# A cross-attention and mixture-of-experts kernel: maxima rows copied by ScalarE, entry loads put later, and the f16 high parts of queries and keys made by ScalarE instead of VectorE

## Chip, cores and metric

One core of one Trainium2 chip. The time is the device time of one launch in microseconds (us); for the kernel before, the median of 3 runs is 543.68 us.

## What is computed

Four sequences (batches) of 512 tokens with 256 features, each with a context of 512 rows. First a gated cross-attention with 16 heads of 16 features, then a gated mixture of 8 experts of which each token takes 2:

```
q = einsum(layernorm(x), Wq) + bq;  k = einsum(ctx, Wk) + bk;  v = einsum(ctx, Wv) + bv
attn = softmax(q k^T / sqrt(16));   x = x + tanh(g_xattn) * (concat(attn v) @ Wo.T + bo)
h = layernorm(x);  logits = h @ gate;  two largest logits -> softmax -> weights
x = x + tanh(g_ffn) * sum over the two experts of weight * (silu(h w0_e) * (h w1_e)) @ wo_e
```

## The kernel before, in words

All engine programs are written out by hand, and each engine does its own instructions strictly in order; semaphores connect them.

**Slots.** The attention runs in 64 slots: 4 batches (`b`) of 4 groups of 4 heads (`g`, numbered through as `q = 4 b + g`, 0 to 15), and for each group 4 slots, one for each 128 keys. A slot is on PE (TensorE) two rounds of score matmuls (`scores`, L1214, into the two halves of the PSUM tensor `SC`), on ACT (ScalarE) two exponentials of 128 x 1024 (L682), and on PE the weighting of the values (`weigh`, L1228, into `PV`). PE does the scores for slot s+1 during slot s; a round of scores waits for the exponential two rounds back.

**Units.** Everything else of the attention is cut into *units*, each of which fills one of the three PSUM banks of `WB` (name: work banks) by PE and is emptied by DVE (VectorE) or ACT. `place(when, ...)` gives every unit a time in slots; sorted, this is the table `order`, in which PE fills and the others empty. PE's unit n first waits until unit n-3 is emptied (`emptied`). The kinds that matter here:

- `k` and `q`: two per batch each, projections of keys and queries (L1142). DVE empties one with two instructions: the f16 high part, projection plus bias (L977), and the f16 low part, what is left of the f32 value (L978). Both go to `nat`; SyncE's queue (SP) then copies them by 12 DMAs per group into the stacked operands `KS` and `QS` (`stack`, L377).
- `max`: 16 per group, a 128 x 512 matmul of queries with keys (L1157); DVE reduces it to its row maximum (L992). They run 3.5 to 7.5 slots ahead of the group's scores.
- `mt`: one per group, the maxima turned by PE into rows (L1163) that DVE scales into `mrow`, a part of `small` (L1004 in batch 0, L1000 later). SP's `maxima` then puts them by two DMAs into row 48 of `QS` (L390). Rows 48 to 63 of `KS` hold -256, so the scores come out with their maximum already subtracted. The first scores of a group wait for these DMAs (`s_mrow`). Because the `max` matmuls contract over 64 rows, from batch 1 on they meet the maximum of the batch before in row 48, and L1000 adds it back.
- `xt`, `v`, `ot`, `at`, `wo`, `xt2`, `gate`, `rank`: the turned rows, values, turned outputs, output projection, router input, logits and ranks. `xt`, `at`, `xt2` are emptied by ACT (L641), the rest by DVE.

**ACT's other work** in the attention: 24 parts of the expert weights, two instructions of 1.06 us each (`high_part`, L652 and L654; POOL, GpSimd, then subtracts, L511), one copy of the group's output (L628), and a few roots and exponentials of the router.

**Lists for the experts.** When the batches' tokens are ranked, POOL writes (token, weight) entries to a table in DRAM by indirect DMAs (`place_early_choice`, L531). SP loads the entries of a tile of 128 rows from there (`load_entries`, L418): those of the first 8 tiles in `first_entries`, of the next 8 in `next_entries`. POOL then gathers the tiles' rows (`gather`, L554), PE turns them (`turn_tile`, L1259), and the 39 tiles run through the experts; ACT scales the output (L712) and POOL adds it to `out` by an indirect DMA (L596).

SP and POOL get their jobs from lists sorted by a time in slots, for instance:

```
jobs.append((rank_slot(1) + 8.2, 4, first_entries, B - 1, 0))
jobs.append((placed_slot(q) if q else -4.2, 1, maxima, b, g))
```

`rank_slot(1)` is 44.8; `placed_slot(q)` is 4 q - 2.9, so 53.1 for group 14 and 57.1 for group 15. Before the first slot stands a *prelude*: the projections of batch 0, the 16 maxima of group 0 and 10 of group 1, and the row statistics (`stats`, L738 to L745) of the last batch, which DVE does right after it has emptied the `mt` of group 0.

Of the kernel before, what the change touches and what calls it, by code (L numbers as in the profile page):

```python
# [9 lines left out]
ALU = mybir.AluOpType  # L10
ACT = mybir.ActivationFunctionType
# [4 lines left out]
WSCALE = 16.0  # L16
PACE = 9
MSCALE = 256.0


def program(nc, x, ctxT, g_xattn, g_ffn, wq, bq, wk, bk, wv, bv, woT, bo, gate, w0, w1, wo, out):
    TOKENS, D = x.shape
    B, _, S = ctxT.shape
# [5 lines left out]
    G = 4  # L29
    NG = H // G  # L30
    VW = DH + 1
    KS_ROWS = 3 * DH
# [11 lines left out]
    NX = 4  # L44
# [6 lines left out]
    with ExitStack() as ctx:  # L51
# [6 lines left out]
        def sem(name):  # L58
            return ctx.enter_context(nc.semaphore(name))
# [7 lines left out]
        bq_s = sb("bq_s", [P, 2, 2], F32)  # L67
# [12 lines left out]
        nat = sb("nat", [P, 2, 2, 2, S], F16)  # L80
# [5 lines left out]
        mrow = small[0:G, :].rearrange("j (g s) -> j g s", g=NG)  # L86
# [67 lines left out]
        NB = 3  # L154
        WB = psum("WB", [P, NB, 512])
# [17 lines left out]
        s_ctx = sem("context_loaded")  # L173
        s_ident = sem("identity_made")
        s_vone = sem("value_ones_set")
        s_qpad = sem("query_rows_padded")
        s_kpad = sem("key_rows_padded")
        s_wscale = sem("key_and_query_weights_scaled")
# [6 lines left out]
        s_fill = sem("work_bank_filled")  # L185
        s_free = sem("work_bank_emptied_by_vector")
        s_copied = sem("work_bank_emptied_by_scalar")
        s_dve = sem("vector_step_done")
        s_pool = sem("pool_step_done")
        s_stack = [sem(f"group{g}_stacked") for g in range(NG)]  # L190
        s_mrow = [sem(f"group{g}_maxima_placed") for g in range(NG)]
# [67 lines left out]
        def rank_slot(b):  # L259
            return gate_slot(b) + (1.1 if b == B - 1 else 1.5)  # L260
# [9 lines left out]
        def placed_slot(q):  # L270

            return max_slots(q)[1] + (0.6 if q else 0.01)
# [40 lines left out]

        def copied(unit):

            return unit[0] in ("xt", "at", "xt2")

        turn = {u: len([v for v in order[:n] if copied(v) == copied(u)]) for n, u in enumerate(order)}

        def emptied(eng, *unit):  # L320
# [26 lines left out]
        def _(sp):  # L347
# [90 lines left out]
            for b in range(B):  # L438
                jobs.append((input_slot(b), 2, store_rows, b, 0))
                jobs.append((projected_slot(b) + 0.8, 3, store_base, b, 0))  # L440
                for g in range(NG):
# [3 lines left out]
                    jobs.append((when, 0.5, stack_queries, b, g))  # L445

                    jobs.append((placed_slot(q) if q else -4.2, 1, maxima, b, g))
            jobs.append((rank_slot(1) + 8.2, 4, first_entries, B - 1, 0))
            jobs.append((rank_slot(B - 2) + 4, 4, next_entries, B - 1, 0))
            for _, _, job, b, g in sorted(jobs, key=lambda j: (j[0], j[1], j[3], j[4])):  # L450
                job(b, g)
# [13 lines left out]
        def _(pool):  # L465
# [109 lines left out]
            for b in range(B):  # L575
# [3 lines left out]
                if b < B - 1:  # L579
                    for n in range(2 * TT):  # L580
                        jobs.append((rank_slot(b) + (0.3 + 0.01 * n if b == B - 2 else 0.7 + 0.9 * n), 3, place_early_choice, 2 * TT * b + n))
            jobs.append((rank_slot(1) + 10, 4, first_gathers, NX))
            for _, _, job, arg in sorted(jobs, key=lambda j: j[0:2]):
                job(arg)

# [37 lines left out]
        def _(act):  # L623
# [14 lines left out]
            def copy_unit(u):  # L638

                act.wait_ge(s_fill, number[u] + 1)  # L640
                nc.scalar.activation(turned[:, u[2], :], WB[:, (number[u] % NB if number[u] < LATE else 0), :], ACT.Copy).then_inc(s_copied, 1)  # L641

            def copy_units(units):
                for u in units:
                    if copied(u):
                        copy_unit(u)

            def high_part(n):
# [12 lines left out]
            def first_deviation(lo, hi):  # L661
                act.wait_ge(s_stats, hi // TT)
                nc.scalar.activation(sd[:, lo:hi], nw[:, 0, lo:hi], ACT.Sqrt).then_inc(s_sqrt, 1)
# [1 line left out]
            scale_weights(1, s_wk)  # L665
            first_deviation(0, TT)
            scale_weights(0, s_wq)
            copy_units(first_units)
            act.wait_ge(s_small, 16 * 4)
            nc.scalar.activation(tg[:, :], gains[:, :], ACT.Tanh).then_inc(s_tanh, 1)  # L670
            first_deviation(TT, TILES)
            act.wait_ge(s_zero, 16 * 3)
            parts = {high_slot(n): n for n in range(3 * NE)}
# [53 lines left out]
        def _(dve):  # L727
            steps = [0]

            def step(ins):  # L730

                steps[0] += 1
                ins.then_inc(s_dve, 1)
                dve.wait_ge(s_dve, steps[0])
# [180 lines left out]
            normalise(0, s_xn, 0)  # L915
            normalise(0, s_xn, 1)
            dve.wait_ge(s_qkbias, 16 * 2)
            step(nc.vector.tensor_scalar(bq_s[:, :, :], bq_s[:, :, :], WSCALE, None, ALU.mult))

            def empty_entries():  # L920
                dve.wait_ge(s_slotno, 1)
# [9 lines left out]
            def finish(n):  # L931
# [38 lines left out]
                if kind in "qk":  # L970
# [3 lines left out]

                            dve.wait_ge(s_stack[g], 16 * 12 * b)
                    high, low = nat[:, t, 0, c, :], nat[:, t, 1, c, :]
                    step(nc.vector.tensor_scalar(high, src, bq_s[:, t, c:c + 1], None, ALU.add))  # L977
                    last = nc.vector.scalar_tensor_tensor(out=low, in0=src, scalar=bq_s[:, t, c:c + 1], in1=high,  # L978
                                                          op0=ALU.add, op1=ALU.subtract)
                elif kind == "v":  # L980
# [9 lines left out]
                elif kind == "max":  # L990
                    _, _, g, tt, j = u
                    last = nc.vector.reduce_max(mx[:, g % 2, tt, (j % 2) * 2 + j // 2:(j % 2) * 2 + j // 2 + 1],  # L992
                                                src, AX_X)
                elif kind == "mt":
                    g = u[2]
                    if b:
                        dve.wait_ge(s_mrow[g], 32 * b)
                    if b:

                        last = nc.vector.scalar_tensor_tensor(out=mrow[:, g, :], in0=src[0:G, :],  # L1000
                                                              scalar=1.0 / MSCALE, in1=mrow[:, g, :],
                                                              op0=ALU.mult, op1=ALU.add)
                    else:
                        last = nc.vector.tensor_scalar(mrow[:, g, :], src[0:G, :], 1.0 / MSCALE, None, ALU.mult)  # L1004
                elif kind == "ot":
                    g = u[2]
                    o = src.rearrange("p (t j w) -> p t j w", t=TT, j=G)
# [101 lines left out]
        def _(pe):  # L1109
# [8 lines left out]
            def unit(u):  # L1118
# [32 lines left out]
                elif kind == "max":  # L1151
# [1 line left out]
                    if (tt, j) == (0, 0):  # L1153
                        pe.wait_ge(s_stack[g], 16 * 12 * (b + 1))
                    r, pair = j % 2, 2 * g + j // 2
                    head = slice(64 * r, 64 * (r + 1))
                    last = nc.tensor.matmul(dst, QS[head, pair, P * tt:P * (tt + 1)],  # L1157
                                            KS[head, pair, :], start=True, stop=True)
                elif kind == "mt":
# [203 lines left out]
```

## Time and profile before

| | |
|---|---|
| median of 3 runs | 543.68 us (543.03 to 545.16) |
| the profiled execution: its own time | 544.08 us |
| its span | 542.3 us |
| prelude | to about 53 us |
| attention | about 53 to 334 us |
| experts (39 tiles) | 334 to 542 us |
| busy in the span | PE 460.4, DVE 390.5, ACT 258.3, POOL 225.8 us |

PE's busy time counts modelled ends of pipelined matmuls, and includes stretches at half clock; a share near 85% doesn't mean that PE is at its limit. In rows of the timeline the first number is the start in us, the second the duration of the merged piece, and the bracket tells how long the engine was idle before it and what ended that.

### The profile page before, as it was taken

How to read it: one execution, taken by the hardware profiler on the slowest of the kernel's cores; microseconds unless marked ns; L12 is line 12 of the kernel's file. 1: busy time of each engine (PE TensorE's matmuls, PEld its weight loads, DVE VectorE, ACT ScalarE, POOL GpSimd, SP SyncE). 2: the span in 40 equal slices, each digit the busy share in tenths (PEclk: the TensorE clock that was granted, in tenths of full speed). 3: DMA queues.
4: the chain of work that ended last, by engine and by line, in shares of the span. 5: the costliest groups of instructions: out<-in, count | busy, mean ns of one | idle time of the engine just before them, and what ended most of it. 6: DMA issues, size and time to landing. Idle time of an engine off the chain costs nothing.

```text
span 542.3 us, 9106 instructions
## 1 busy us (share of the span) xinstructions
PE 460.4 (85%) x2730; PEld 217.2 (40%) x2730; DVE 390.5 (72%) x887; ACT 258.3 (48%) x323; POOL 225.8 (42%) x186
## 2 busy tenths in 40 slices
PE   3777998889988689978898497899979999999992
PEld 1411223222334122433123132566655666666661
DVE  8789787998778888798887654676864666555551
ACT  2203676985675784876577477232311222222220
POOL 6402252442322366232345206243554666755433
PEclk9955999999989899999689889999999999999997
DMA  8423114331344141234130211234244444444322
GB/s 270 127 80 87 50 42 128 116 107 40 92 109 146 54 107 41 61 116 129 24 102 2 72 47 8 24 82 95 20 41 41 61 62 77 63 66 70 50 30 30
DMA packets 33694, 40.23 MB, mean 74 GB/s; under 512 B 12625, under 2 KB 25745, under 8 KB 33649
## 3 DMA queue, kind: packets, MB, share of 16 engines
q0 software_dynamic: 12544, 24.95, 22.2%
q1 hardware_dynamic: 21104, 14.71, 10.7%
q8 instruction: 26, 0.43, 0.4%
q14 instruction: 20, 0.16, 0.2%
HBM read 23.25 MB, written 10.02 MB: 61 GB/s over the span
## 4 chain that ended last, share of the span: by engine, by line
PE 46%; DVE 24%; issue 10%; DMA 10%; POOL 4%; SPq 2%; ACT 2%; POOLq 1%; ACTq 0%
DVE mx L992 12%; PE PV L1228 7%; PE WB L1142 6%; DMA out<-E,filled 5%; PE WB L1157 4%; PE SC L1114 4%; PE SC L1115 3%; PE SC L1116 3%; PE SC L1214 2%; PE WB L1178 2%; DVE xn L776 2%; PE WB L1168 2%; DMA entry_by_slot<-entry,slot 2%; DVE nat L977 2%; PE WB L1280 2%
## 5 line engine op out<-in xcount | busy, mean ns | idle before, releaser
L992 DVE TENSOR_REDUCE mx<-WB 128x1 f32<-128x512 f32 x256 | 161.3, 682 | 26.8 <-PE WB L1157 25.9
L682 ACT ACTIVATE E<-SC 128x1024 f32<-128x1024 f32 x128 | 125.6, 1023 | 68.3 <-PE SC L1214 67.8
L511 POOL TENSOR_TENSOR WE<-stage,WE 128x1024 f16<-128x1024 f32 x24 | 51.0, 2124 | 138.7 <-ACT stage L654 138.7
L1157 PE MATMUL WB<-KS,QS 64*128 64x512 f16 x256 | 78.5, 424 | 27.9 <-DVE mx L992 21.0
L596 POOL DMA_INDIRECT out<-E,filled x39 | 61.8, 1584 | 71.0 <-ACT E L712 39.5
L1228 PE MATMUL PV<-E,V 128*17 128x512 f32 x512 | 72.5, 640 | 1.2 <-ACT E L682 0.8
L1062 DVE CAST nat<-WB 128x256 f16<-128x256 f32 x39 | 16.5, 424 | 69.8 <-PE WB L1259 68.0
L705 ACT ACTIVATE E<-SC 128x512 f32<-128x512 f32 x39 | 23.3, 597 | 89.6 <-PE SC L1116 89.6
L1214 PE MATMUL SC<-QS,KS 64*128 64x512 f16 x256 | 58.5, 401 | 8.4 <-DMA QS<-small 6.1
L1157 PEld LDWEIGHTS WB<-KS,QS 64*128 64x128 f16 x256 | 18.0, 95 | 118.3 <-DVE mx L992 76.2
L1114 PE MATMUL SC<-WE,nat 128*128 x156 | 59.3, 380 | 3.3 <-DVE nat L1064 1.7
L1115 PE MATMUL SC<-WE,nat 128*128 x156 | 59.2, 379 | 0.0
L1116 PE MATMUL SC<-WE,nat 128*128 x156 | 59.2, 379 | 0.0
L554 POOL DMA_INDIRECT stage<-rows_by_token,filled x39 | 38.8, 994 | 25.6 <-issue 10.3
L531 POOL DMA_INDIRECT entry_by_slot<-entry,slot x32 | 31.4, 980 | 41.0 <-DVE slot L835 32.6
L1077 DVE CAST nat<-WB 128x512 f16<-128x512 f32 x39 | 26.5, 681 | 2.7 <-PE WB L1280 2.7
L1079 DVE TENSOR_TENSOR nat<-WB,nat 128x512 f16<-128x512 f32 x39 | 27.0, 692 | 1.3
L1071 DVE TENSOR_TENSOR E<-SC,E 128x512 f32<-128x512 f32 x39 | 26.5, 680 | 0.0
L1142 PE MATMUL WB<-c,w 128*128 128x512 f32 x32 | 18.2, 704 | 9.7 <-DMA c<-in_ctxT 9.0
L1114 PE MATMUL PV<-WE,nat 128*128 x96 | 26.2, 273 | 0.2 <-issue 0.2
L712 ACT ACTIVATE E<-PV,filled 128x256 f32<-128x256 f32 x24 | 11.3, 472 | 31.5 <-PE PV L1116 30.1
L1115 PE MATMUL PV<-WE,nat 128*128 x96 | 26.2, 273 | 0.0
(151 smaller groups left out, 719.9 us busy)
## 6 DMA issues: line engine op xcount, KB each, us to landing
stage<-in_w POOLq DMA_DIRECT2D x16, 512.0 KB, 4.2
stage<-in_wo POOLq DMA_DIRECT2D x8, 512.0 KB, 4.4
KS<-nat SPq DMA_DIRECT2D x96, 32.0 KB, 2.3
QS<-nat SPq DMA_DIRECT2D x96, 32.0 KB, 2.0
c<-in_ctxT POOLq DMA_DIRECT2D x4, 512.0 KB, 5.9
out<-X SPq DMA_DIRECT2D x4, 512.0 KB, 3.5
rows_by_token<-xn SPq DMA_DIRECT2D x4, 512.0 KB, 4.4
X<-in_x SPq DMA_DIRECT2D x1, 1536.0 KB, 10.9
```

The source lines that it names most:

```text
L511: nc.gpsimd.tensor_tensor(WE[:, e, 2 * m + 1, :], part_stage(n), WE[:, e, 2 * m, :], ALU.subtract).then_inc(s_wsplit, 1)
L554: pool.indirect_dma_start(xg[:, i % NX, :], None, (rows_d[0:KNOWN - S, :] if i < BEGIN else rows_d[0:KNOWN, :] if i < FIRST else rows_d[:, ...
L596: pool.indirect_dma_start((out[0:KNOWN - S, :] if i < BEGIN else out[0:KNOWN, :] if i < FIRST else out[:, :]), bass.IndirectOffsetOnAxis(f ...
L682: nc.scalar.activation(E[:, n % 4, :, :], SC[:, n % 2, :, :], ACT.Exp, scale=SCORE_SCALE).then_inc(s_exp, 1)
L992: last = nc.vector.reduce_max(mx[:, g % 2, tt, (j % 2) * 2 + j // 2:(j % 2) * 2 + j // 2 + 1], src, AX_X)
L1114: nc.tensor.matmul(dst, sh, mh, start=first, stop=False)
L1115: nc.tensor.matmul(dst, sh, ml, start=False, stop=False)
L1116: return nc.tensor.matmul(dst, sl, mh, start=False, stop=last)
L1142: last = nc.tensor.matmul(dst, w32[:, t, k, P * c:P * (c + 1)], rows[:, k, :], start=(k == 0), stop=(k == KD - 1))
L1157: last = nc.tensor.matmul(dst, QS[head, pair, P * tt:P * (tt + 1)], KS[head, pair, :], start=True, stop=True)
L1214: last = nc.tensor.matmul(SC[:, n % 2, r, :], KS[head, 2 * g + pp, P * st:P * (st + 1)], QS[head, 2 * g + pp, :], start=True, stop=True)
L1228: last = nc.tensor.matmul(PV[32 * j:32 * j + VW, :], V[:, b % 2, st, G * g + j, :], E[:, (2 * s + j // 2) % 4, j % 2, :], start=(st == 0), ...
```

## The change

1. `mt` becomes a unit that ACT empties (a plain scaled copy, 4 x 512). The previous maximum isn't added any more: the `max` matmuls contract over 48 rows instead of 64.
2. ACT makes the high part of each `q` and `k` unit (`Identity` with a bias operand); DVE waits for it (`s_high`) and makes the low part.
3. `first_entries` moves on SP from slot 53.0 to 57.15, behind the maxima of groups 14 and 15. `first_gathers` moves in POOL's list from 54.8 to 59.0.
4. In the prelude, ACT does the copy of group 0's maxima after the `Tanh` and ahead of the second root.

```
-            return unit[0] in ("xt", "at", "xt2")
+            return unit[0] in ("xt", "at", "xt2", "mt")
...
-            jobs.append((rank_slot(1) + 8.2, 4, first_entries, B - 1, 0))
+            jobs.append((placed_slot(NG * B - 1) + 0.05, 4, first_entries, B - 1, 0))
...
-            jobs.append((rank_slot(1) + 10, 4, first_gathers, NX))
+            jobs.append((rank_slot(B - 2) + 0.2, 4, first_gathers, NX))
...
+                if u[0] == "mt":
+                    if u[1]:
+                        act.wait_ge(s_mrow[u[2]], 32 * u[1])
+                    nc.scalar.activation(mrow[:, u[2], :], WB[0:G, number[u] % NB, :], ACT.Copy,
+                                         scale=1.0 / MSCALE).then_inc(s_copied, 1)
+                    return
...
+            def high_unit(u):
+
+                t, b, c = "qk".index(u[0]), u[1], u[2]
+                if b == 0 and (t, c) == (1, 0):
+                    act.wait_ge(s_bqk, 1)
+                if b and (t, c) == (1, 0):
+                    for g in range(NG):
+
+                        act.wait_ge(s_stack[g], 16 * 12 * b)
+                act.wait_ge(s_fill, number[u] + 1)
+                nc.scalar.activation(nat[:, t, 0, c, :], WB[:, number[u] % NB, :], ACT.Identity,
+                                     bias=bq_s[:, t, c:c + 1]).then_inc(s_high, 1)
...
-            copy_units(first_units)
+            copy_units([u for u in first_units if u[0] != "mt"])
             act.wait_ge(s_small, 16 * 4)
             nc.scalar.activation(tg[:, :], gains[:, :], ACT.Tanh).then_inc(s_tanh, 1)
+            copy_units([u for u in first_units if u[0] == "mt"])
             first_deviation(TT, TILES)
...
-                    step(nc.vector.tensor_scalar(high, src, bq_s[:, t, c:c + 1], None, ALU.add))
+                    dve.wait_ge(s_high, high_turn[u] + 1)
...
-                elif kind == "mt":
...
-                        last = nc.vector.tensor_scalar(mrow[:, g, :], src[0:G, :], 1.0 / MSCALE, None, ALU.mult)
...
-                    head = slice(64 * r, 64 * (r + 1))
+                    head = slice(64 * r, 64 * r + KS_ROWS)
```

The order of PE's and of POOL's instructions stays what it was. Three places show what moves. First SP's queue, from the stacking of batch 3's last group on; `QS<-small` is `maxima`, `filled<-entry_by_slot` is one load of entries, of which `first_entries` makes eight. Before:

```order
L377 DMA KS<-nat 16x1024 x6
L377 DMA QS<-nat 16x1024 x6
L390 DMA QS<-small 1x2x512 x2
L415 TENSOR_LOAD small
L415 ISA x2
L418 ISA
L418 DMA filled<-entry_by_slot 128x2
...
L390 DMA QS<-small 1x2x512 x2
L410 DMA out<-X 128x4x256
L396 DMA rows_by_token<-xn 128x4x256
```

And with the change:

```order
L380 DMA KS<-nat 16x1024 x6
L380 DMA QS<-nat 16x1024 x6
L393 DMA QS<-small 1x2x512 x4
L413 DMA out<-X 128x4x256
L399 DMA rows_by_token<-xn 128x4x256
L393 DMA QS<-small 1x2x512 x2
L418 TENSOR_LOAD small
L418 ISA x2
L421 ISA
L421 DMA filled<-entry_by_slot 128x2
```

The eight loads have gone behind the maxima DMAs of group 14 (the second half of the x4), two stores, and the maxima DMAs of group 15.

Second, DVE in the prelude, from the maxima of group 0 on (`small` is the `mt` of group 0). Before:

```order
L992 TENSOR_REDUCE mx<-WB 128x1 x16
L1004 TENSOR_SCALAR small<-WB 4x512
L738 BN_STATS st<-X 128x6 x4
L743 BN_AGGR mv<-st 128x2 x4
L745 TENSOR_SCALAR nw<-mv 128x4
L928 TENSOR_SCALAR bo_b<-bo_b,tg 128x256
L992 TENSOR_REDUCE mx<-WB 128x1 x6
```

And with the change:

```order
L1018 TENSOR_REDUCE mx<-WB 128x1 x16
L763 BN_STATS st<-X 128x6 x4
L768 BN_AGGR mv<-st 128x2 x4
L770 TENSOR_SCALAR nw<-mv 128x4
L954 TENSOR_SCALAR bo_b<-bo_b,tg 128x256
L1018 TENSOR_REDUCE mx<-WB 128x1 x6
```

The statistics now follow the last reduction directly.

Third, ACT where batch 1's keys and queries are projected, in slots 1 to 5 (`nat` a high part, `E` exponentials, `WE` and `stage` a part of the weights, `OT` the group's output). Before:

```order
L682 ACTIVATE E<-SC 128x1024 x4
L652 ACTIVATE WE<-stage 128x1024
L654 ACTIVATE stage<-stage 128x1024
L682 ACTIVATE E<-SC 128x1024 x2
L628 ACTIVATE OT<-PV 128x512
```

And with the change:

```order
L707 ACTIVATE E<-SC 128x1024 x2
L662 ACTIVATE nat<-WB,bq_s 128x512
L707 ACTIVATE E<-SC 128x1024
L662 ACTIVATE nat<-WB,bq_s 128x512
L707 ACTIVATE E<-SC 128x1024
L676 ACTIVATE WE<-stage 128x1024
L678 ACTIVATE stage<-stage 128x1024
L662 ACTIVATE nat<-WB,bq_s 128x512
L707 ACTIVATE E<-SC 128x1024 x2
L631 ACTIVATE OT<-PV 128x512
L662 ACTIVATE nat<-WB,bq_s 128x512
```

The four high parts stand between the exponentials, each at the place at which PE fills its unit.

## Rows read from the trace of the kernel before

**Rows 1.** Busy time by stretch: start:end, length, PE, PEld, DVE, ACT, POOL, PEclk, DMA

```profile
250.00:300.00 50.00, 42.38 (x258) 13.76 (x254) 41.05 (x115) 34.06 (x40) 20.81 (x16) 0.86 0.19 49
450.00:500.00 50.00, 50.00 (x332) 33.24 (x330) 29.98 (x56) 11.78 (x22) 32.00 (x25) 1.00 0.42 66
```

**Rows 2.** Waits from 60 to 330 us: who waited for whom, us in total, times, longest

```profile
ACT E L682 <- PE SC L1214: 66.5, 45, 6.6
PE WB L1157 <- DVE mx L992: 16.8, 31, 1.8
PE SC L1214 <- DMA QS<-small: 6.1, 1, 6.1
PE SC L1214 <- ACT E L682: 2.2, 4, 1.0
```

**Rows 3.** Timeline, 299 to 315 us: SP, PE and DVE about the longest wait

```profile
299.68 8.56 SPq L418 DMA_DIRECT2D filled<-entry_by_slot  x8
306.75 0.72 DVE L776 TENSOR_SCALAR xn<-X,mv,rstd 128x256 f32<-128x256 f32 x2
308.29 1.26 SPq L390 DMA_DIRECT2D QS<-small  x2
310.62 0.61 PE L1214 MATMUL SC<-QS,KS 64*128 64x512 f16 x2 [6.06 <-DMA QS<-small]
312.01 1.11 PE L1183 MATMUL WB<-ident,xn 128*128 128x128 f32 x4
313.05 1.81 PE L1228 MATMUL PV<-E,V 128*17 128x512 f32 x8
314.80 0.39 PE L1157 MATMUL WB<-KS,QS 64*128 64x512 f16 x2
315.12 0.66 PE L1183 MATMUL WB<-ident,xn 128*128 128x128 f32 x4
```

**Rows 4.** Timeline, 37 to 46 us: the prelude after group 0's maxima

```profile
38.69 0.68 DVE L1004 TENSOR_SCALAR small<-WB 4x512 f16<-4x512 f32 x1 [1.19 <-PE WB L1163]
39.30 1.38 DVE L738 BATCH_NORM_STATS2 st<-X 128x6 f32<-128x256 f32 x4
```

**Rows 5.** Timeline, 205 to 209 us: one key unit of batch 3

```profile
207.85 0.75 DVE L977 TENSOR_SCALAR nat<-WB,bq_s 128x512 f16<-128x512 f32 x1 [0.89 <-PE WB L1142]
208.18 1.02 ACT L682 ACTIVATE E<-SC 128x1024 f32<-128x1024 f32 x1 [2.59 <-PE SC L1214]
```

**Rows 6.** Groups of instructions: count, busy us, mean ns of one, idle before

```profile
L641 ACT ACTIVATE turned<-WB 128x512 f32<-128x512 f32 x16 | 9.5, 597 | 6.4 <-PE WB L1183 5.4 <-PE WB L1172 0.7
L712 ACT ACTIVATE E<-PV,filled 128x256 f32<-128x256 f32 x24 | 11.3, 472 | 31.5 <-PE PV L1116 30.1
L682 ACT ACTIVATE E<-SC 128x1024 f32<-128x1024 f32 x128 | 125.6, 1023 | 68.3 <-PE SC L1214 67.8
```

**Rows 7.** Timeline, 104 to 108 us: the maxima rows of group 4

```profile
104.65 3.75 ACT L682 ACTIVATE E<-SC 128x1024 f32<-128x1024 f32 x4
107.02 0.66 PE L1168 MATMUL WB<-ident,OT 128*128 128x128 f32 x4
```

**Rows 8.** Timeline, 262 to 269 us, the router's work for batch 1: PE's wait behind it

```profile
268.12 0.39 PE L1157 MATMUL WB<-KS,QS 64*128 64x512 f16 x1 [0.79 <-DVE att L1013]
```

**Rows 9.** Timeline, 318 to 359 us: SP and POOL between attention and experts

```profile
318.57 1.18 SPq L390 DMA_DIRECT2D QS<-small  x2
334.10 0.97 POOL L531 DMA_INDIRECT entry_by_slot<-entry,slot  x1 [0.30 <-issue]
346.09 8.51 SPq L418 DMA_DIRECT2D filled<-entry_by_slot  x8
358.93 0.99 POOL L554 DMA_INDIRECT stage<-rows_by_token,filled  x1 [0.30 <-issue]
```

**Rows 10.** Busy time by stretch of 2 us, as in rows 1: around a fall of PE's clock

```profile
270.00:272.00 2.00, 0.71 (x6) 0.12 (x2) 1.87 (x6) 0.38 (x1) 1.39 (x3) 1.00 0.57 135
...
274.00:276.00 2.00, 2.00 (x12) 0.19 (x5) 0.91 (x2) 1.16 (x2) 0.00 (x0) 0.50 0.24 51
```

More of the change, by code:

```diff
@@ L175, in program @@
         s_vone = sem("value_ones_set")
+        s_bqk = sem("query_and_key_biases_scaled")
+        s_high = sem("query_and_key_high_parts_made")
         s_qpad = sem("query_rows_padded")
@@ L314, in copied @@
         def copied(unit):
-            return unit[0] in ("xt", "at", "xt2")
+            return unit[0] in ("xt", "at", "xt2", "mt")
+        high_turn = {u: len([v for v in order[:n] if v[0] in ("q", "k")]) for n, u in enumerate(order)}
         turn = {u: len([v for v in order[:n] if copied(v) == copied(u)]) for n, u in enumerate(order)}
@@ L640, in copy_unit @@
                 act.wait_ge(s_fill, number[u] + 1)
-                nc.scalar.activation(turned[:, u[2], :], WB[:, (number[u] % NB if number[u] < LATE else 0), :], ACT.Copy).then_inc(s_copied, 1)
+                if u[0] == "mt":
[4 more added lines that the diff above has]
+                    return
+                nc.scalar.activation(turned[:, u[2], :], WB[:, (number[u] % NB if number[u] < LATE else 0), :], ACT.Copy).then_inc(s_copied, 1)
+            def high_unit(u):
[8 more added lines that the diff above has]
+                                     bias=bq_s[:, t, c:c + 1]).then_inc(s_high, 1)
             def copy_units(units):
                 for u in units:
-                    if copied(u):
+                    if u[0] in ("q", "k"):
+                        high_unit(u)
+                    elif copied(u):
                         copy_unit(u)
@@ L917, in _ @@
             dve.wait_ge(s_qkbias, 16 * 2)
-            step(nc.vector.tensor_scalar(bq_s[:, :, :], bq_s[:, :, :], WSCALE, None, ALU.mult))
+            nc.vector.tensor_scalar(bq_s[:, :, :], bq_s[:, :, :], WSCALE, None, ALU.mult).then_inc(s_bqk, 1)
+            dve.wait_ge(s_bqk, 1)
             def empty_entries():
@@ L993, in finish @@
                                                 src, AX_X)
-                elif kind == "mt":
[L995 to L1003, printed above, removed]
-                        last = nc.vector.tensor_scalar(mrow[:, g, :], src[0:G, :], 1.0 / MSCALE, None, ALU.mult)
                 elif kind == "ot":
```

## The prediction

> **What bounds the kernel now.** I read the busy time by stretch first, then the waits, then the timeline at the places that the change touches. Late in the experts PE is busy all of the time, [rows 1], so that stage has its own length and hands on whatever the attention gives it. In the attention PE is busy 42.4 of 50 us with DVE at 41.1 and ACT at 34.1, [rows 1]: nobody is full, and the length comes from the ring PE - DVE - PE through three banks. The waits say the same, [rows 2]: PE waits 16.8 us in 31 pieces for DVE's reductions, 2.2 us for exponentials, and 6.1 us in one single piece for the DMA of maxima rows. ACT waits 66.5 us for scores, so it has room on average.
>
> The single piece is seen in [rows 3]. SP issues the eight entry loads from 299.68 on, 8.56 us long, and only then, at 308.29, the two DMAs with group 14's maxima. PE has nothing it may do and sits idle 6.06 us, until 310.62; DVE has finished its own work at 306.75 + 0.72 = 307.47. Then PE's turning and value matmuls take 1.11 and 1.81 us at half clock, where the same turning takes 0.66 at 315.12.
>
> **A: the entry loads moved, 5.6 us gained.** The maxima now leave SP ahead of the loads. Group 14's rows are copied near 299, so with 1.26 us of issue and some 2 us of flight (310.62 less 308.29 is 2.3) they lie in place near 302.5, two us before PE asks for them at 310.62 - 6.06 = 304.56. What is late next is the normalised row, which PE turns (L1183): DVE has it at 307.47. From there 0.66 for turning and about 1.0 for the values at full clock (1.81 at half) bring PE to the next pair of `max` matmuls at 309.2, which before started at 314.80, [rows 3]. That is 5.6. Bounds: 4.0 if the clock is at half there all the same, 6.5 if the normalised rows come earlier too.
>
> The loads don't vanish. They start after group 15's maxima (318.57 + 1.18 = 319.75), take 8.56, and land at about 330.5; POOL's eight placements of batch 2, which must wait for them, end 10.2 us later (eight at 1.27: 0.97 and 0.30 between), at 341, where they ended at 334.10 + 0.97 = 335.07, [rows 9]. SP started the next loads at 346.09, that is 11.0 after; now at 352. The first gather that needs one is at 358.93, [rows 9], and a load is there some 3 us after its issue, at 355. So 4 us are left, and the delay costs nothing; POOL's gathers ahead of that one are bound by PE's own pace. (These times are those of before; all of them move together.)
>
> **B: the prelude, 1.5 us gained.** After group 0's maxima DVE sat idle 1.19 us for PE's turned rows and then copied them in 0.68, ahead of the statistics at 39.30, [rows 4]. Now the statistics start at once: 1.19 + 0.68 = 1.87, of which I take 1.75 for the semaphores between. Behind them stands an unbroken DVE chain until the first slots. Against that, ACT now makes the second key's high part ahead of the turned rows of batch 0, which delays the queries by about 0.25. Bounds 0.5 and 1.9.
>
> **C: high parts, 0.8 us gained.** DVE's high part takes 0.75 us, but in the slots with keys and queries DVE had been idle for 0.89 waiting for PE, and the low part that follows needs the high part, [rows 5]. So an instruction leaves DVE, but not the chain: what counts is ACT's duration against DVE's. ACT is idle at that point (2.59 us before the exponential at 208.18). A 128 x 512 copy from PSUM takes ACT 597 ns. The one ACT row with a per-partition operand, L712, takes 472 for 256 columns, [rows 6]; without it 256 columns would be 384, by the slope from 512 to 1024 columns (597 and 1023 ns in the same rows), so the operand adds 88. That makes 685, and 12 units x (751 - 685) = 0.8. Bounds: 12 x (751 - 597) = 1.8 gained, and nothing. ACT's weight parts and exponentials slide by 0.3 to 1.3 us there, and each has more than that until PE asks for it.
>
> The Trainium skill, page "ScalarE: Activation LUTs", section "What ACT_TABLE_LOAD costs", gives 280 ns + 0.833 per column for an activation whose bias is such an operand: 707 ns, and the sum by it would be 0.5 here instead of 0.8. The same page's "Rules for kernel authors" wants additions on VectorE, not ScalarE, which speaks against this change; the rows of this kernel have it the other way round for f32 out of PSUM, 751 ns on DVE and 597 on ACT for the same 128 x 512 [rows 5, 6].
>
> **D: maxima rows, 0.3 us gained.** Here 0.67 us leave DVE 14 more times, 9.4 in all, but I replayed each place by hand in the timeline and found little of it on the path. In three patterns it is lost. Where a projection of keys or values stands behind it, PE is the bound. Where the turned outputs (`ot`) follow, their bank is the one that `mt` must free, and ACT comes to the copy only behind two exponentials or a weight part: at group 4 ACT runs four exponentials without a pause, the copy goes in after the second, at 104.65 + 1.88 = 106.5, and ends at 107.13, and PE's turning at 107.02 comes 0.15 later, [rows 7]; group 2 loses 0.35, groups 6 and 10 lose 0.1 each. Where DVE normalises rows next to POOL's subtraction, it waits for POOL anyway. It is kept at group 12, where DVE runs the router's work without a pause up to the wait of 0.79 us for it, [rows 8]: 0.65; perhaps half of 0.6 at group 11, and 0.1 at group 13. 0.65 + 0.3 + 0.1 - 0.7 = 0.3. Bounds: 2.0 lost, 2.5 gained. The 48 rows in place of 64 cost nothing: a pair of `max` matmuls keeps its tile of 64 rows.
>
> **The sum** is 5.6 + 1.5 + 0.8 + 0.3 = 8.2 us. Made against the profiled execution, 544.08 (span 542.3 and 1.8 around it), it gives 535.9. The median stands 0.4 below that execution, so I predict 535.5.
>
> **Rivals.**
>
> *The clock.* PE's granted clock falls to 0.50 (1.2 of 2.4 GHz) behind stretches with little for it to do: 0.71 of 2.00 us busy from 270, and half clock from 274, [rows 10]. There are such falls near 154, 185, 257, 274 and 309 us; that at 257 lasts about 10 us. They hang on how DVE's router work meets PE's. Only that of 309 is in my sum. If shorter DVE chains take away one or two more, 3 us more are gained: 532. If a fall stays at 309, and another comes, A is worth 4 and 1.5 are lost: 538.5. Chances 0.15 and 0.15.
>
> *All that leaves DVE counts.* If DVE bounds the attention throughout, 12 x 0.75 + 14 x 0.67 = 18.4 leave the path: with A and B, 544 - 25.5 = 518, and half of it 527. For it: DVE is the releaser of most of PE's waits. Against it: DVE is idle at every key and query unit. Chance 0.08.
>
> *The maxima don't become early.* ACT makes a root (`sd`) ahead of group 14's copy and waits for DVE's variances with it, to about 299. If that, or a store ahead of it on SP, holds the maxima until past 304.6, A shrinks to some 3, and the time is 538. Chance 0.07.
>
> *ACT becomes the bound (slower).* ACT gets 12 x 0.685 + 14 x 0.6 = 16.6 us. Round 100 us it is busy without a pause already, [rows 7], and a weight part of 2.1 us can stand ahead of a copy for which PE's third bank waits. If ACT is the last one at all of these places, 16.6 come onto the path against 18.4 that leave DVE without use, A + B = 7.1 gained: 544.1 + 9.5 = 553. It decides from the point at which ACT's added work on the path exceeds 7.1, that is at 11 or more of the 26 places; the trace shows ACT idle for over 2 us at the keys and queries, and PE's waits for it are 2.2 us in all. Chance 0.04.
>
> **How the numbers follow.** My forecast has 0.51 of the chance. Range: from the bounds of C and D and the clock, 531 to 539.5; this leaves out most of the DVE case, ACT as the bound, and the far ends. A measurement here can tell 0.5% (2.7 us) from no change. Faster by more needs 541.0 or less: all but the slower rival and an unlucky mix of bounds (A at 4, D at 2.0 lost, B at 0.5), 0.91. Within 0.5%: 0.06. Slower: 0.03.
>
> **What would show it.** Right: no wait of PE for `QS<-small` over 1 us; the eight loads after both maxima issues; PE full from the first tile on, with no wait at tile 8; DVE's statistics directly at 37.6 and the first scores 1.5 earlier; high parts of 0.68 us on ACT, the low part about 0.07 earlier after PE's projection than before; DVE's busy time less by 20, but the attention from the first slot to slot 55 shorter by only about 1. Wrong: that stretch shorter by 5 or more (DVE or clock), waits of PE for ACT's `small` or `E` of over 5 us in sum (ACT), or a wait of PE for gathered rows before tile 12.

## The result: 2.8 us faster instead of 8.2, and the profile after

| | before | changed |
|---|---|---|
| median of 20 runs each | 544.57 us | 541.14 us (538.64 to 544.33) |
| ratio | | 0.9949, 95% interval 0.9935 to 0.9963 |
| the profiled execution, own time / span | 544.08 / 542.3 us | 539.18 / 537.5 us |
| busy DVE / ACT | 390.5 / 258.3 us | 371.1 / 275.2 us |

By the ratio 2.8 us are gained (2.0 to 3.5). The change was measured twice more, each time beside other kernels on one chip: 0.9924 (0.9895 to 0.9952) and 0.9935 (0.9909 to 0.9961). DVE lost 19.4 us of work and ACT got 16.9, close to the forecast; the time is not where I put it.

The changed kernel by stretch (columns as in [rows 1]) and its waits from 60 to 330 us (as in [rows 2]):

```profile
250.00:300.00 50.00, 40.73 (x252) 12.94 (x252) 40.50 (x115) 36.49 (x44) 20.81 (x16) 0.90 0.18 50
450.00:500.00 50.00, 50.00 (x331) 33.28 (x330) 29.98 (x56) 11.78 (x22) 31.04 (x24) 1.00 0.40 64
```

```profile
ACT E L707 <- PE SC L1229: 30.0, 35, 2.5
DVE nat L1004 <- ACT nat L662: 20.2, 12, 2.1
PE WB L1172 <- DVE mx L1018: 15.9, 28, 1.8
```

The wait for `QS<-small` is gone, and PE waits for DVE's reductions about as much as before (15.9 us against 16.8). Although DVE has less to do, the attention is no shorter ahead of the old stall. From the first exponential to the first of slot 55 it took 253.4 us before and 253.9, 254.6 and 255.0 in the three traced executions of the changed kernel; I had forecast about 1 us less. Of the 20.2 us that DVE now waits for high parts, 10.5 are the projections' time, during which it was idle before as well:

```profile
DVE nat L977 <- PE WB L1142: 10.5, 12, 1.3
```

The rest is the time of the high parts themselves. DVE made them before (12 of 0.75 us) and now waits while ACT makes them.

The place of the stall, timeline of the changed kernel (SP, ACT, DVE, PE), and below it the stretches around it:

```profile
297.59 1.16 SPq L393 DMA_DIRECT2D QS<-small  x2
298.88 3.77 ACT L707 ACTIVATE E<-SC 128x1024 f32<-128x1024 f32 x4
304.74 0.39 PE L1172 MATMUL WB<-KS,QS 48*128 48x512 f16 x1 [1.74 <-DVE mx L1018]
305.20 0.73 DVE L801 TENSOR_SCALAR xn<-X,mv,rstd 128x256 f32<-128x256 f32 x2
306.07 1.00 PE L1198 MATMUL WB<-ident,xn 128*128 128x128 f32 x4 [0.73 <-DVE xn L801]
307.00 1.91 PE L1243 MATMUL PV<-E,V 128*17 128x512 f32 x8
308.84 0.61 PE L1172 MATMUL WB<-KS,QS 48*128 48x512 f16 x2
315.61 2.66 SPq L421 DMA_DIRECT2D filled<-entry_by_slot  x3
```

```profile
304.00:306.00 2.00, 0.60 (x3) 0.11 (x3) 2.00 (x6) 0.62 (x1) 0.00 (x0) 1.00 0.01 4
306.00:308.00 2.00, 1.93 (x12) 0.78 (x12) 1.12 (x2) 1.00 (x2) 0.00 (x0) 0.55 0.58 196
308.00:310.00 2.00, 2.00 (x14) 0.60 (x6) 0.52 (x1) 0.60 (x1) 0.00 (x0) 0.60 0.20 67
```

The maxima leave at 297.59, the loads at 315.61, and PE is never held by them. But PE is busy for 0.60 us of the two before 306, waiting for DVE's reductions and for the normalised rows, and behind that its clock is at half all the same: turning and values take 1.00 and 1.91 us, much as in [rows 3] (1.11 and 1.81), not 0.63 and 1.05 as at full clock. The four exponentials ahead start at 298.88, and the next pair of `max` matmuls at 308.84, 9.96 us later; before, the same two stood at 300.87 and 314.80, 13.93 apart. So this place gave 3.97 here.

### The profile page after: what moved, and what is told of

Read it like the earlier page. It is cut to its first block, busy times and chain, and to the rows that moved or that the text cites. A ratio compares the mean times of both kernels' runs of the same rounds, so it can differ in the third digit from the quotient of the medians.

```text
span 537.5 us, 9128 instructions
## 1 busy us (share of the span) xinstructions
PE 461.1 (86%) x2730; PEld 218.1 (41%) x2730; DVE 371.1 (69%) x855; ACT 275.2 (51%) x355; POOL 225.8 (42%) x186
## 4 chain that ended last, share of the span: by engine, by line
PE 35%; DVE 21%; DMA 15%; issue 14%; ACT 5%; POOL 5%; SPq 3%; POOLq 2%; DVEq 0%; ACTq 0%
DVE mx L1018 11%; DMA out<-E,filled 11%; PE PV L1243 7%; PE WB L1157 5%; PE WB L1172 4%; PE WB L1193 3%; PE SC L1229 2%; SPq L380 2%; ACT E L707 2%; DVE xn L801 2%; POOL out L599 2%; POOL stage L557 2%; PE WB L1164 2%; PE SC L1129 2%; DMA QS<-nat 2%
## 5 line engine op out<-in xcount | busy, mean ns | idle before, releaser
L1172 PE MATMUL WB<-KS,QS 48*128 48x512 f16 x256 | 79.3, 426 | 27.8 <-DVE mx L1018 18.1
L1172 PEld LDWEIGHTS WB<-KS,QS 48*128 48x128 f16 x256 | 18.1, 95 | 118.6 <-DVE mx L1018 74.3
L1129 PE MATMUL SC<-WE,nat 128*128 x156 | 60.1, 386 | 2.3 <-DVE nat L1079 1.7
L1130 PE MATMUL SC<-WE,nat 128*128 x156 | 60.0, 385 | 0.0
L1131 PE MATMUL SC<-WE,nat 128*128 x156 | 59.6, 382 | 0.0
L1004 DVE SCALAR_TENSOR_TENSOR nat<-WB,bq_s,nat 128x512 f16<-128x512 f32 x16 | 12.0, 752 | 25.2 <-ACT nat L662 25.2
```

Source lines behind the costliest of these rows:

```text
L1129: nc.tensor.matmul(dst, sh, mh, start=first, stop=False)
L1130: nc.tensor.matmul(dst, sh, ml, start=False, stop=False)
L1131: return nc.tensor.matmul(dst, sl, mh, start=False, stop=last)
```

## Experiments

Kernels of one group ran on one chip and share the runs of the kernel before; each ratio is to that, its interval is 0.002 to 0.004 wide to either side (about 1.5 us). In all that follows "A" is the entries, "B" the prelude, "C" the high parts and "D" the other maxima rows. Single traces are compared by the starts of the same exponential.

### First group: the entries, and what is left without them

Entries alone, on the kernel before:

```
-            jobs.append((rank_slot(1) + 8.2, 4, first_entries, B - 1, 0))
+            jobs.append((placed_slot(NG * B - 1) + 0.05, 4, first_entries, B - 1, 0))
-            jobs.append((rank_slot(1) + 10, 4, first_gathers, NX))
+            jobs.append((rank_slot(B - 2) + 0.2, 4, first_gathers, NX))
```

> The kernel before with the entry loads and first gathers moved, nothing else. Theory 1 (the maxima stall is worth about 4.5 because PE's clock stays at half around 305 to 310 us, and the high parts and maxima copies on ScalarE lose about 1): 4.5 faster than before, ratio 0.992, no wait of PE for QS<-small over 1 us, turning and value matmuls near 305 still at 1.0 and 1.8 us. Theory 2 (the stall is worth its full 5.6 to 6, and the moved copies and high parts lose 4 us): 6 faster, ratio 0.989. Theory 3 (the gain seen in the profile of the changed kernel is the prelude and the shorter VectorE work, the stall only moves elsewhere): 0 to 2 faster.

Measured: 0.992 (0.9892 to 0.9948), 4.4 us gained, as the first theory has it. Its trace shows half clock from 307 to 311. The two lines, loads and gathers, were not tried one without the other.

The changed kernel with these two lines undone:

> The changed kernel with the entry loads and first gathers where they were. Theory 1: prelude 1.75 gained, high parts and maxima copies about 1 to 1.5 lost, so 0.5 faster than before, ratio 0.999; the wait of 6 us for QS<-small is back. Theory 2: 2.5 slower than before, ratio 1.0045. If VectorE's freed 18 us count: 3 or more faster.

Measured: 0.9993 (0.9966 to 1.0021), 0.4 gained with about 1.5 of uncertainty. So nearly all that the change gains, it gains by the entries.

High parts back on VectorE (maxima rows and entries as changed):

```
-                    if u[0] in ("q", "k"):
-                        high_unit(u)
-                    elif copied(u):
+                    if copied(u):
...
-                    dve.wait_ge(s_high, high_turn[u] + 1)
+                    step(nc.vector.tensor_scalar(high, src, bq_s[:, t, c:c + 1], None, ALU.add))
```

> The changed kernel with the high parts back on VectorE; entries moved, maxima rows by ScalarE, 48 rows. Theory 1: the high parts cost 0.5 (one unit at slot 33 waits for the landing of stacking DMAs, the others come out even), so 0.5 faster than the changed kernel, ratio to before 0.994. Theory 2: 1.5 or more faster than the changed kernel, 0.992. My prediction's term: 0.8 slower than the changed kernel, 0.9965.

Measured: 0.990 (0.9868 to 0.9932), 5.5 gained. My term said that this kernel would be slower than the change by 0.8; it comes out ahead of it, though the changed kernel was not in this group.

The same with VectorE copying all maxima rows but group 0's:

```
-            return unit[0] in ("xt", "at", "xt2", "mt")
+            return unit[0] in ("xt", "at", "xt2") or unit[0] == "mt" and unit[1:3] == (0, 0)
...
+                    last = nc.vector.tensor_scalar(mrow[:, g, :], src[0:G, :], 1.0 / MSCALE, None, ALU.mult)
```

> As the previous one, but of the maxima rows only group 0's is copied by ScalarE (with the statistics right behind the reductions); the other 15 are copied by VectorE without the addition, 48 rows. Theory 1: maxima copies on ScalarE lose 1 to 1.5 in the slots (groups 2, 3, 14 behind high parts, exponentials or the root), so 1 to 1.5 faster than the previous kernel, ratio to before 0.9915. Rival: ScalarE's copies take work off VectorE where it counts and this kernel is the same or 0.5 slower than the previous one.

Measured: 0.9889 (0.9861 to 0.9916), 0.6 from the one before: not told apart.

### Second group: the change again, and the high parts

> The changed kernel once more, beside the next three on one chip. Both theories: 2.8 faster than before, ratio 0.995, as in the first measurement; if the chips differ and not the kernels, 0.991, since entries moved alone gave 4.4 and the rest 0.4.

Measured: 0.9924 (0.9895 to 0.9952), between the two.

High parts on ScalarE in batch 0 alone:

```
                     if u[0] in ("q", "k"):
-                        high_unit(u)
+                        if u[1] == 0:
+                            high_unit(u)
...
-                    dve.wait_ge(s_high, high_turn[u] + 1)
+                    if b == 0:
+                        dve.wait_ge(s_high, high_turn[u] + 1)
+                    else:
+                        step(nc.vector.tensor_scalar(high, src, bq_s[:, t, c:c + 1], None, ALU.add))
```

> The changed kernel with ScalarE's high parts for batch 0 alone; from batch 1 on VectorE makes them again. Theory 1 (high parts on ScalarE gain 0.5 in the prelude, where VectorE never stops, and lose in the slots, where a unit stands behind exponentials and the copy then comes late): best of all so far, 0.5 faster than with all high parts on VectorE, ratio 0.989, first slot as early as in the changed kernel. Rival (high parts cost nothing, the 2.6 between the changed kernel and the one with them back is chip and chance): the same as the changed kernel of this call within 1 us.

Measured: 0.9937 (0.9914 to 0.996), not told apart from the changed kernel beside it: the rival's outcome. The half microsecond in the prelude cannot be put down to the high parts: between executions of the changed kernel itself the first exponential moves by 1 us.

High parts alone, on the kernel before (the diff's `high_unit` and the wait for `s_high`, nothing else):

> The kernel before with the high parts on ScalarE and nothing else. Theory 1: prelude gains 0.4, slots lose 1 to 2: slower than before by 1, ratio 1.002. My prediction's term: 0.8 faster, 0.9985. Handover alone (ScalarE ends at 0.69, VectorE starts 0.10 later, together 0.83 as before): no change, 1.000.

Measured: 1.0002 (0.9976 to 1.0028): no change, as the handover says. One key unit of the changed kernel, to be read beside [rows 5]:

```profile
204.82 1.98 PE L1157 MATMUL WB<-c,w 128*128 128x512 f32 x4 [0.21 <-DVE mx L1018]
206.84 0.69 ACT L662 ACTIVATE nat<-WB,bq_s 128x512 f16<-128x512 f32 x1 [1.21 <-PE WB L1157]
207.63 0.75 DVE L1004 SCALAR_TENSOR_TENSOR nat<-WB,bq_s,nat 128x512 f16<-128x512 f32 x1 [1.67 <-ACT nat L662]
```

PE ends at 206.80 and the low part starts at 207.63, 0.83 later. Before, the second key unit's high part took 0.75 from 207.85, PE had ended at 207.81, and the low part started at 208.64: 0.83 too. Before, it is 0.82 or 0.83 in all twelve units of the slots. In the changed kernel it is 0.83 in nine of them, 0.94 in the first key unit of batches 1 and 2, and 1.27 in that of batch 3, which also waits for a DMA (below).

Batch 3's keys and queries 0.4 slots later, on the version with high parts on VectorE:

```
-                place(at + 1.9 + 0.75 * c if b else -1, "k", b, c)
+                place(at + (2.3 if b == B - 1 else 1.9) + 0.75 * c if b else -1, "k", b, c)
...
-                place(at + 3.2 + 0.8 * c if b else -0.98, "q", b, c)
+                place(at + (3.6 if b == B - 1 else 3.2) + 0.8 * c if b else -0.98, "q", b, c)
```

> The changed kernel with high parts on VectorE, and batch 3's key and query units 0.4 slots later. Theory (batch 3's first key unit waits in some executions for the landing of the last stacking DMAs, PE then idles 1 to 1.3 us and its clock falls, 1 to 2.5 us lost in these executions): no wait for QS<-nat at that unit, 0.5 to 1 faster than with the high parts back alone, ratio 0.9885, and a narrower spread. Rival (the wait is rare or covered): same as that kernel, 0.990.

Measured: 0.9913 (0.9883 to 0.9943): nothing gained over the version that it is made from (0.990, on another chip), the rival's outcome. The wait that it removes is real, here in the changed kernel and in that with the entries alone:

```profile
202.00 0.69 ACT L662 ACTIVATE nat<-WB,bq_s 128x512 f16<-128x512 f32 x1 [0.94 <-DMA QS<-nat]
```

```profile
203.15 0.75 DVE L977 TENSOR_SCALAR nat<-WB,bq_s 128x512 f16<-128x512 f32 x1 [1.67 <-DMA QS<-nat]
```

It appears in 8 of the 15 traced executions in which these units kept their place, with either engine at the high part, and not in two more of the changed kernel. It goes by when a DMA lands, not by the change.

### Third group: prelude, rows, and a better version

Group 0's rows on ScalarE alone, on the kernel before:

```
-            return unit[0] in ("xt", "at", "xt2")
+            return unit[0] in ("xt", "at", "xt2") or unit == ("mt", 0, 0)
...
-            copy_units(first_units)
+            copy_units([u for u in first_units if u[0] != "mt"])
...
+            copy_units([u for u in first_units if u[0] == "mt"])
             first_deviation(TT, TILES)
```

> The kernel before with only group 0's maxima rows copied by ScalarE, the statistics right behind the reductions. Prediction's term: 1.5 faster, ratio 0.997, statistics 1.75 earlier after the last reduction. Rival (the prelude is bound by the loads from DRAM and what starts the first scores comes no earlier): first exponential less than 0.5 earlier, 1.000.

Measured: 0.9976 (0.9949 to 1.0003), 1.3 gained; in its trace the first exponential is 2.34 earlier (46.95 against 49.29), of which 0.47 lie ahead of the end of the last reduction (37.03 against 37.50): B is 1.87. The changed kernel shows the same join, with nothing of [rows 4] between:

```profile
32.57 4.27 DVE L1018 TENSOR_REDUCE mx<-WB 128x1 f32<-128x512 f32 x7
36.76 1.39 DVE L763 BATCH_NORM_STATS2 st<-X 128x6 f32<-128x256 f32 x4
```

All other rows on ScalarE alone (the same `copied`, for every group but that one):

> The kernel before with the maxima rows of all groups but the first of batch 0 copied by ScalarE, 48 rows, nothing else. Theory (the copy comes behind exponentials, a weight part or the root, and costs at groups 2, 3, 4 and 14 more than VectorE gets back): 1 to 1.5 slower than before, ratio 1.002, with steps of 0.4 to 0.5 at about 76 and 106 us. Prediction's term: 0.3 faster, 0.9995. If VectorE's freed 9 us count: 3 or more faster.

Measured: 1.001 (0.9982 to 1.0038), with steps of 0.5 at 76 us and 0.5 at 107 us. The two places, in the changed kernel:

```profile
76.17 0.57 ACT L647 ACTIVATE small<-WB 4x512 f16<-4x512 f32 x1
76.79 0.66 PE L1183 MATMUL WB<-ident,OT 128*128 128x128 f32 x4 [0.48 <-ACT small L647]
```

```profile
102.66 1.92 ACT L707 ACTIVATE E<-SC 128x1024 f32<-128x1024 f32 x2
104.46 0.57 ACT L647 ACTIVATE small<-WB 4x512 f16<-4x512 f32 x1
104.94 1.90 ACT L707 ACTIVATE E<-SC 128x1024 f32<-128x1024 f32 x2
```

At group 2 PE waits 0.48 us for the copy. At group 4 four exponentials ran without a pause in [rows 7]; now the copy stands in the middle and the third starts 0.48 late. I had asked when PE gets its bank, not what the copy does to the exponentials behind it. The changed kernel has both steps in all three of its executions, and no kernel with VectorE's copies has them.

There is a third such place, at group 14, just ahead of the old stall. ACT's copy stands behind its root, and PE waits for it:

```profile
297.62 0.66 PE L1183 MATMUL WB<-ident,OT 128*128 128x128 f32 x4 [0.60 <-ACT small L647]
```

This wait of 0.60 is in all nine kernels with group 14's rows on ScalarE, in the one of this experiment too, and in none of the eleven with them on VectorE.

A candidate, made of the edits above: A, group 0's rows and batch 0's high parts on ScalarE, the rest on VectorE, later keys:

> Entries moved; group 0's maxima rows and batch 0's high parts on ScalarE, all other maxima rows (without the addition, 48 rows) and high parts on VectorE; batch 3's keys and queries 0.4 slots later. If the parts add: entries 4.4, prelude 2.2, later keys 0.7, nothing lost in the slots: 7 faster than before, ratio 0.987. If the stages give back what they are handed at random (clock falls, gathers): 5, ratio 0.991, no better than the kernel with keys later and all maxima rows on ScalarE.

Measured: 0.9907 (0.9876 to 0.9938), 5.1 gained: the second outcome, the parts don't add up to 7.

The candidate, with the rows of groups 11, 12 and 13 on ScalarE too:

```
-            return unit[0] in ("xt", "at", "xt2") or unit[0] == "mt" and unit[1:3] == (0, 0)
+            return unit[0] in ("xt", "at", "xt2") or unit[0] == "mt" and unit[1:3] in ((0, 0), (2, 3), (3, 0), (3, 1))
```

> As the first of this call, with the maxima rows of groups 11, 12 and 13 on ScalarE too, where VectorE has the router's work. Prediction's positive part of the rows: 1.0 faster than the first (0.65 at group 12, 0.3 at group 11, 0.1 at group 13), ratio 0.985. Rival: the freed 0.67 us meet another wait, no difference.

Measured: 0.9881 (0.9848 to 0.9913), 537.34 us, the lowest median so far; by the times it is not told apart from the candidate. In the traces the largest step between the two, 2.1 us (between the starts of slots 46 and 50), stands at one instruction; 1.6 more are a half clock at 330 us that only the candidate has. First the kernel with group 12's rows on VectorE, then that with them on ScalarE:

```profile
264.13 2.12 POOL L514 TENSOR_TENSOR WE<-stage,WE 128x1024 f16<-128x1024 f32 x1 [3.12 <-ACT stage L679]
264.17 2.14 DVE L904 TENSOR_TENSOR small<-small,ntile 1x56 f32<-1x56 f32 x1
267.59 0.45 PE L1181 MATMUL WB<-KS,QS 48*128 48x512 f16 x1 [2.85 <-DVE att L1037]
```

```profile
263.88 0.21 DVE L904 TENSOR_TENSOR small<-small,ntile 1x56 f32<-1x56 f32 x1
264.21 2.12 POOL L514 TENSOR_TENSOR WE<-stage,WE 128x1024 f16<-128x1024 f32 x1 [3.12 <-ACT stage L679]
265.37 0.39 PE L1181 MATMUL WB<-KS,QS 48*128 48x512 f16 x1 [1.10 <-DVE att L1037]
```

### Fourth group: do C and D stand in each other's way?

A and B as changed, high parts and the other maxima rows on either engine:

> The changed kernel, the corner of a square of four kernels on one chip in which entries and prelude are as in the change and only high parts and maxima rows go back and forth. Adding up the single parts (entries 4.4, prelude 1.3, high parts 0, rows 0.5 lost) gives 5.1 faster than before, 0.9905; with the two kinds of ScalarE work in each other's way, 3 faster, 0.9945.

> High parts on ScalarE, maxima rows of all groups but the first on VectorE (no addition, 48 rows). Added up: 0.5 faster than the changed kernel. In each other's way: 2 to 2.5 faster than the changed kernel, 0.990.

> High parts on VectorE, maxima rows on ScalarE. Added up: the same as the changed kernel. In each other's way: 2 to 2.5 faster, 0.990.

> Both on VectorE, only group 0's rows on ScalarE. Added up: 0.5 faster than the changed kernel. In each other's way: 2.5 faster, no more than the two before, so that the effects of the two don't add: 0.9895.

| | rows ScalarE | rows VectorE |
|---|---|---|
| high parts ScalarE | 0.9935 (0.9909 to 0.9961) | 0.9932 (0.9904 to 0.9961) |
| high parts VectorE | 0.9906 (0.9878 to 0.9933) | 0.9914 (0.9884 to 0.9943) |

Going by the ratios, high parts on ScalarE lose 1.6 or 1.0 us, each with about 2 of uncertainty; the rows make 0.2 lost or 0.4 gained. "In each other's way" asked for 2 or more from taking either away where the other stays, and for no more from taking both; the rows give 0.2, and both 1.1. The square speaks against a large joint cost, though its uncertainty could hide a small one.

### Fifth group: one small product earlier

On the candidate:

```
-                    if n == number["rank", 1] + 2 * part + 3:
+                    if n == number["rank", 1] + (4 if part == 1 else 2 * part + 3):
```

> As the kernel with entries moved, group 0's rows and batch 0's high parts on ScalarE, the rest on VectorE and later keys, but VectorE does the list's small products (1 x 56) one reduction earlier. Theory (in the kernels whose VectorE copies group 12's rows, this instruction with two SBUF operands starts just after POOL's subtraction and takes 2.14 us instead of 0.21, because it waits for the end of POOL's instruction; that is why group 12's copy is worth more than its 0.67): it takes 0.21 again, PE's wait of 2.85 us for att near 267 shrinks to about 1, and 1 us is gained over the kernel it is made from: ratio 0.9895. Rival (2.14 is a disturbance of another kind): it takes 2 us again.

Measured: 0.988 (0.9838 to 0.9923). The candidate (0.9907) was not in this group, so a gain in time over it is not shown. The product starts ahead of POOL and is short again, and PE no longer waits for `att` there (its longest wait, for a reduction, is 1.29 us):

```profile
264.55 0.21 DVE L904 TENSOR_TENSOR small<-small,ntile 1x56 f32<-1x56 f32 x1
...
265.11 2.12 POOL L514 TENSOR_TENSOR WE<-stage,WE 128x1024 f16<-128x1024 f32 x1 [3.12 <-ACT stage L679]
```

> The fastest kernel so far once more (maxima rows of groups 11, 12, 13 and 0 on ScalarE), beside the previous one. If its 0.988 holds: ratio 0.988. By the theory of the two SBUF operands it keeps at most 0.5 to 1 over the previous kernel.

Measured: 0.989 (0.9856 to 0.9925), the same as the one before it. With the collision gone, group 12's copy brings nothing that can be measured. By the ratios these two are 6.0 and 6.5 us under the kernel before, against 2.8 to 4.1 for the change; neither was measured beside the changed kernel on one chip.

## Why the prediction was wrong, step by step

**A, 5.6 predicted.** The entries alone gained 4.4 (2.8 to 5.9), 4.64 by their trace (exponentials at 300.30, matmuls at 309.59, 9.29 apart), and the trace of the change shows 3.97. The order of events was right: maxima in place early, the normalised rows next, the loads' delay without cost (no wait of PE at tile 8). The step that failed is "about 1.0 for the values at full clock", with the 0.66 for turning ahead of it: the two take 1.00 and 1.91 in the change. PE's clock falls to half between 306 and 312 in 11 of the 15 kernels with the entries moved, one traced execution each. In one of the other four it had fallen at 298 already; in the remaining three the stretch gave 5.7. One of them, the fastest trace of the third group:

```profile
298.38 3.77 ACT L708 ACTIVATE E<-SC 128x1024 f32<-128x1024 f32 x4
305.02 0.63 PE L1207 MATMUL WB<-ident,xn 128*128 128x128 f32 x4 [0.73 <-DVE xn L802]
305.58 1.05 PE L1252 MATMUL PV<-E,V 128*17 128x512 f32 x8
306.56 0.39 PE L1181 MATMUL WB<-KS,QS 48*128 48x512 f16 x2
```

8.18 us from the exponentials to the matmuls, 5.75 less than before. So the mechanism was right and the size was right at the wrong clock; my 4.0 "if the clock is at half there all the same", given as a bound, was the likely value. By the exponentials before and behind the place (slots 54 and 58) the entries give 5.74 to 5.75 in the three kernels with full clock and 4.21 or 4.22 in the five with half clock that also leave group 14's rows to VectorE. In the three executions of the change they give 3.66 or 3.67, and in the three other kernels with half clock and that copy on ScalarE 3.67, 4.00 and 4.00. So 0.2 to 0.55 us go with group 14's copy and PE's wait of 0.60 for it: in the trace of the change the last normalised row is ready 7.05 us behind the start of the four exponentials, against 6.49 in the eight kernels with that copy on VectorE. This wait was not in my sum.

Why the clock stays up in three kernels is not shown. PE's idle time just ahead does not decide it: in the fastest trace it is the same 1.40 of 2 us as in the change, and the clock stays at full all the same:

```profile
303.00:305.00 2.00, 0.60 (x3) 0.12 (x4) 2.00 (x6) 1.02 (x2) 0.00 (x0) 1.00 0.00 0
```

**What A hands on.** In the changed kernel's trace the gain stands at 5.65 at the last exponential of the attention (4.03 and 3.77 in its two other executions), and 1.6 of it are lost at the experts' first tile:

```profile
330.00:332.00 2.00, 1.84 (x5) 0.82 (x6) 0.01 (x1) 0.69 (x1) 1.70 (x2) 0.52 0.03 1
332.00:334.00 2.00, 2.00 (x8) 0.70 (x6) 0.00 (x0) 0.00 (x0) 1.39 (x3) 0.63 0.02 1
```

A half clock there, between 328 and 338, is seen in 9 of the 15 kernels with the entries moved and in one of the 5 without. I had it at full clock, as before. That the moved loads cause it was not tried.

**B, 1.5 predicted:** 1.87 in the trace of B alone, by the ratio 1.3 (0.2 lost to 2.8 gained). The semaphores that I took off the 1.87 cost nothing.

**C, 0.8 predicted:** nothing gained, perhaps 1 lost. ACT's duration was well estimated:

```profile
L662 ACT ACTIVATE nat<-WB,bq_s 128x512 f16<-128x512 f32 x16 | 11.0, 687 | 21.1 <-PE WB L1157 18.2 <-DVE bq_s L943 2.0 <-DMA QS<-nat 0.9
```

687 ns against my 685. The Trainium skill, page "ScalarE: Activation LUTs", section "What ACT_TABLE_LOAD costs", gives 280 ns + 0.833 per column, an estimate of 707 for 512 columns; the trace has 20 less. The failed step is "what counts is ACT's duration against DVE's": the handover counts too. DVE followed itself 0.04 after its end; after ACT's end it follows 0.10 late, and 0.06 x 12 is what 66 ns x 12 should have brought. The first key unit of each later batch starts its low part 0.11 later than before even without a wait for a DMA, 0.3 in all. Where the rest of a loss of about 1 us would come from, no trace shows.

**D, 0.3 predicted:** 0.5 lost when alone, with 1.5 of uncertainty, 0.2 lost and 0.4 gained in the square. Its parts: group 2 lost 0.48 at once (predicted 0.35), group 4 0.48 (0.15, and by another way), and group 14, which my list leaves out, makes PE wait 0.60 and takes 0.55 off what the entries give in the change. Group 12's rows on ScalarE escape a collision that I hadn't seen; the traced execution of the kernel before did not have it either, so that gain is not in this pair of traces. I also counted 14 groups, and 15 move besides group 0. That the total is within 1 us of my number is luck. The 48 rows have no run of their own: a pair of `max` matmuls takes 0.39 us with either.

**The sum.** Singly measured, the parts make 4.4 + 1.3 - 0.1 - 0.5 = 5.1; the change made 2.8, 4.1 and 3.5. Each single ratio is uncertain by 1.5 us, so their sum by some 3, and the remaining difference is not settled. The rival that fits best is the clock's second half: a fall stays at 309 and another comes (538.5 in my text). It comes true in part, and is still too low by 2.6, since C and D bring nothing.

**What I had not weighed** is how much one execution differs from the next: runs of the changed kernel span 5.7 us. Its three traced executions differ by clock falls (at 113, 233 and 253 us in two of them, at 153 in the third), of which the one at 113 costs 1.1 us each time, by the first exponential (1 us), and by the keys' wait. I built my sum on one execution of before, as if each of its falls were fixed.

## What to carry to other kernels

When a stall is removed, PE need not get full clock behind it. Here it fell in 11 of 15 kernels and stayed up in three with the same work just ahead, a matter of 1.5 us; so price what follows at both clocks, and don't take the better one as the forecast where PE's work stays thin. An instruction given to another engine saves its duration less one more handover, and it delays everything behind it on its new engine, so ask for both sides, at every place that moves. Ahead of a sum in tenths of a microsecond, find what the same kernel does from run to run.

## What the hardware showed unexpectedly

A VectorE product of 56 elements in one partition takes 0.21 us, and 2.14 to 2.18 when it starts just behind POOL's subtraction of 128 x 1024: it then ends with POOL's instruction (266.31 against 266.25 above). This was so in 7 of the 8 kernels with group 12's rows on VectorE, and in none of the 11 with them on ScalarE; in the eighth, the kernel before, the product started 0.39 us ahead of POOL. Moving it by one reduction removed it. The Trainium skill, page "SBUF — State Buffer", section "SBUF: two separate sides", has the rule: the pair of SBUF ports that VectorE and GpSimd share is locked for a whole instruction, and a VectorE operation with two SBUF inputs is blocked by a GpSimd one that reads SBUF and started first. The traces agree: the product is long where it starts up to 0.04 us behind POOL, and short where it starts ahead.

In the experts PE waits for a gathered tile near 400 us in each of the 20 traces, 1.2 to 3.6 us; in the kernel with the entries alone it waited twice more, 0.97 and 1.42 us, and that execution ended only 0.4 us ahead of before although it had ended the attention 4.8 ahead (1.7 of this went at the first tile, where its clock fell too). What the attention gains can be lost there.
